# Cross attention: queries projected into four PSUM banks, and each batch's latents normed in pieces beside them

## The chip, the cores and the metric

The kernel runs on one core of one Trainium2 chip. The metric is the device time of one execution in microseconds (us). TensorE (PE in the profile) does the matrix products and transposes, VectorE (DVE) and ScalarE (ACT) the elementwise work and what leaves PSUM, GpSimd (POOL) some elementwise work beside them, SyncE (SP) the loads. PSUM has eight banks of 128 x 512 floats. Each engine runs its own queue in order; engines wait for one another on semaphores.

## The reference

```
x = x + xattn(ctx_1024, layernorm(x), mask)     # 16 heads of 64; each batch's 4096 context rows, and its own 256 latents
x = x + attn(layernorm(x))                      # linear attention
for i in range(6):                              # six layers
    x = local_attention(shift(x)) + x
    x = ffn(shift(x)) + x

xattn:  lat = layernorm(latents) * g2 + b2      # latents are already a layernorm of x: two norms in a row
        q = lat @ Wq;  k, v = split(concat(layernorm(ctx) * g1 + b1, lat) @ Wkv)
        w = softmax(where(mask, q k^T / 8, -max));  out = (w v) @ Wout
```

`x` is 4 x 256 x 256, `ctx_1024` 4 x 4096 x 256. Only the first part, the cross attention, is touched.

## The kernel before, in words

The cross attention goes through a sequence of **steps**. A step takes 256 rows of keys: a chunk of the context, or the batch's own latents. There are four batches ("turns"). The first step is the latents of batch 1, written out by hand. Then comes, for each turn, a loop over those chunks that the mask leaves anything of (`batch(turn)`; the chunks are found on the chip, and the loops branch on a word of bits), and behind it, for turns 1 to 3, `change(turn)`: the step over the latents of the next batch, in which the outputs of the finished batch are also normalised, projected through `Wout` and added to `x` (`add_x`).

Float32 products that have to be exact are done with three products of split operands, so each projection leaves PSUM twice: ACT copies the high part (`queries_out`, `keys_out`), and DVE subtracts to get the low part (`queries_low`, `keys_low`). In one step:

- `project_q` (only with latents): the queries of the new batch, in four quarters `j` of two pairs of heads, each one PSUM bank wide. Before, quarter `j` goes to bank `PROJ + j % 2`, so that quarters 2 and 3 wait until DVE's `queries_low` has read quarters 0 and 1 (`q_done`). Banks 0 and 1 are PROJ, 2 and 3 SCORE, 4 and 5 TURN, 6 and 7 OUT.
- `keys`: four quarters again, through PROJ and PROJ + 1; quarter 0 waits for the bank's last reader, quarters 2 and 3 for `keys_low` of quarters 0 and 1. Between them PE transposes probabilities of the step before (`turn_probs`).
- `scores`, one pair of heads at a time, two pairs in flight; DVE's `minima` adds the mask's bias and takes each row's minimum, which frees the banks (`s_read`). After pairs 3 and 7 `running` updates the running minimum, ACT computes `drops` and then the exponentials `exps` of four pairs.
- `values`: the values of the 256 rows, in four quarters, which DVE copies out (`values_out`).
- `prepare_next`: DVE norms the next chunk (`norm`: two instructions of statistics, two that aggregate them, one add of epsilon; POOL takes the power -1/2 in `root`; two that subtract and multiply), PE transposes it (`turn_next`), and DVE writes it out in parts (`input_next`).

The latents of a batch are two norms in a row of two tiles of 128 rows, kept in `y_all`; `turn_lat` transposes them on PE and waits for `lats_done`. Before, batches 1 and 2 are normed in the first step, and 3 and 4 together in `rest_of_latents`, inside `change(1)`, behind `keys_low` of quarters 0 and 1 and ahead of `prepare_next` and `keys_low` of quarters 2 and 3. POOL splits the value half of `Wkv` (L1154) once batch 2's latents are done, by its wait for `lats_done` to be 2.

Lines: `project_q` matmuls are L430, `keys` L449, `scores` L477, `values` L490, the transposes of the chunk L410 and of the latents L417; `norm` is L802 to L810, `queries_low` L874, `keys_low` L885, `minima` L894; ACT's copies are L674 (queries) and L680 (keys), `drops` L693, `exps` L698.

Of the kernel before, what the change touches and what calls it, by code (L numbers as in the profile page):

```python
# [24 lines left out]
P = 128  # L25
# [209 lines left out]
def cross_attention(k):  # L235
# [5 lines left out]
    with ExitStack() as ctx:  # L241
# [63 lines left out]
        VALUES, FIRST_VALUES = (PROJ, PROJ + 1, SCORE, SCORE + 1), (PROJ, PROJ + 1, PROJ, PROJ + 1)  # L305
# [44 lines left out]
        def _(sp):  # L350
# [12 lines left out]
            begin_at(sp, 4, (q_full, q_high, q_done, fin_full, fin_done))  # L363
# [35 lines left out]
        def _(pe):  # L399
# [13 lines left out]
            def turn_lat(turn, bank):  # L413
                pe.wait_ge(lats_done, min(turn, 3))
# [6 lines left out]
            def project_q(u, turn):  # L421
                pe.wait_ge(lat_done, turn)
                pe.wait_ge(v_done, u - 8)
                for j in range(4):
                    if j >= 2:
                        pe.wait_ge(q_done, turn * 4 + j - 1)
                    for i in range(2):
                        pair = 2 * j + i
                        for kk in range(KD):
                            ins = pe.matmul(ps[:, PROJ + j % 2, i * T:(i + 1) * T], wq[:, kk, pair * P:(pair + 1) * P],  # L430
                                            latT[:, kk, :], start=kk == 0, stop=kk == KD - 1)
                    ins.then_inc(q_full, 1)
# [23 lines left out]
            def lat_keys(u, turn, last=None):  # L456
                keys(u, latT_parts[turn % 2], lambda j: pe.wait_ge(q_done, turn * 4 + 3 + j), last, turn - 1)
# [6 lines left out]
            def scores(u, pair, banks=PAIR_SCORE):  # L464
# [4 lines left out]
                if pair == 1:  # L469
# [107 lines left out]
            lat_keys(U, 1)  # L577
            pe.wait_ge(layer_rows_in, 16 * KINDS)
# [3 lines left out]
            for pair in range(PAIRS):  # L582
                scores(U, pair, FIRST_SCORE)
                if pair == 1:
                    pe.wait_ge(layer_cols_done, 1)
                    turn_next(U, attended(pe, 0) > 0)
                if pair == 3:
                    values(U, (0, 1), latT_parts[1])
            for j in (2, 3):
                pe.wait_ge(v_done, U + 4 * (j - 1))  # L590
                values(U, (j,), latT_parts[1], FIRST_VALUES)
            pe.wait_ge(s_read, 2 * U)
            pe.wait_ge(inT_done, pe.snap(uc_reg))
            turn_lat(2, TURN)
            pe.wait_ge(v_done, 2 * U)
# [61 lines left out]
        def _(act):  # L657
# [12 lines left out]
            def queries_out(u, turn):  # L670
                act.wait_ge(s_full, u)
                for j in range(4):
                    act.wait_ge(q_full, turn * 4 + j + 1)
                    act.activation(qT[:, HIGH, 2 * j:2 * j + 2, :], ps[:, PROJ + j % 2, :].rearrange("p (g n) -> p g n", g=2),  # L674
# [77 lines left out]
            for j in range(4):  # L752
                keys_out(U, j)
            for part in range(2):
# [37 lines left out]
        def _(dve):  # L792
# [6 lines left out]
            def norm(ch, src, dst, ln, tiles):  # L799
# [8 lines left out]
                dve.tensor_scalar(var[:, 0:len(tiles)], mv[:, 0:len(tiles), 1], EPS, None, ALU.add).then_inc(ln_var, 1)  # L808
                dve.wait_ge(ln_rstd, ln + 1)
# [3 lines left out]
            def latents(ln, tiles):  # L813

                *_, last = norm(chain, lambda t: k.x[:, t, :], lats, ln, tiles)
                chain.link(last)
                *_, last = norm(chain, lambda t: lats[:, t, :], lats, ln + 1, tiles)
                last.then_inc(lats_done, 1)

            dve.wait_ge(x0_in, 16)  # L820
# [48 lines left out]
            def queries_low(turn, js=range(4)):  # L869

                for j in js:
# [3 lines left out]
                                             in0=ps[:, PROJ + j % 2, :].rearrange("p (g n) -> p g n", g=2),  # L875
# [63 lines left out]
            def prepare_next(more):  # L939
                with dve.If(more):  # L940
                    uc, ln = dve.snap(uc_reg), dve.snap(ln_reg)
                    ch = Chain(dve, dve_step, dve.snap(step_reg))
                    dve.wait_ge(ctx_in, uc + U)
                    hold(dve, dve_held)
                    for ins in norm(ch, lambda t: ctx_raw[:, t, :], xn, ln, range(KT)):
                        ins.then_inc(xn_ready, U // KT)
                    dve.reg_add(uc_reg, uc_reg, U)
                    dve.reg_add(ln_reg, ln_reg, 1)
                    done(ch)

# [26 lines left out]
            queries_low(1, (0,))  # L977
            dve.wait_ge(x_in, 16)
            second = range(TT, 2 * TT)
            *_, last = norm(chain, lambda t: k.x[:, t, :], lats, 2, second)  # L980
            chain.link(last)
            queries_low(1, (1, 2))
            *_, last = norm(chain, lambda t: lats[:, t, :], lats, 3, second)
# [1653 lines left out]
```

## Time and profile before

| what | value |
|---|---|
| time, median of 3 runs | 2179.26 us (2178.26 to 2181.72) |
| the profiled execution's own time | 2178.05 us |
| its span, first to last instruction | 2176.2 us |
| mean granted TensorE clock | 0.987 of full |
| PE / DVE / ACT / POOL busy | 2078.6 / 1705.7 / 1358.6 / 508.8 us |
| first step, from the start to ACT's first copy of the next step's keys | 67.98 us |
| the three changes, from the bias memset to the end of `add_x` | 62.71, 51.22 and 51.23 us |

The shares of busy time are averages over the whole kernel, of which the cross attention is about the first third. A stage is read by its own waits: the timeline gives instructions in order of start with the idle time ahead of each, and what released it.

### The profile page before, as it was taken

The page shows a single profiled execution, that of the slowest core. Times are in us where ns is not written, and L with a number is a line of the kernel's source. Part 1 is how long each engine was busy: PE and PEld are TensorE (multiplying, and loading weights), DVE is VectorE, ACT ScalarE, POOL GpSimd, SP SyncE. Part 2 cuts the span into 40 slices and gives each one's busy share as a digit, 9 for nine tenths or more (in the row PEclk, how much of TensorE's full clock was granted, in tenths as well). Part 3 has the DMA queues.
Part 4 walks back from the last instruction along what each step waited for, and adds up shares of the span by engine and source line. Part 5 has one row for each costly group of instructions (what it writes and reads, how often), then busy time and mean ns, then how long its engine had stood idle before and what let it go on. Part 6 is the DMA issues. An engine that isn't in the chain of part 4 may idle for free.

```text
span 2176.2 us, 50521 instructions
## 1 busy us (share of the span) xinstructions
PE 2078.6 (96%) x16872; PEld 1706.4 (78%) x16872; DVE 1705.7 (78%) x4850; ACT 1358.6 (62%) x3948; POOL 508.8 (23%) x292
## 2 busy tenths in 40 slices
PE   5999899999998998999999999999999999999988
PEld 4787687787786676888888888888888888888877
DVE  6787778678676487888888888888889888988882
ACT  2776557657665245676667666766667666766652
POOL 2111110110011332232223222232223222322220
PEclk9999999999999999999999999999999999999989
DMA  3000000000000400021012011201120111011000
GB/s 118 7 11 1 6 7 5 6 8 5 6 26 0 155 11 13 14 71 28 24 46 70 14 33 52 71 14 33 52 72 13 34 52 49 26 33 52 14 13 20
DMA packets 47053, 69.96 MB, mean 32 GB/s; under 512 B 9157, under 2 KB 33781, under 8 KB 46581
## 3 DMA queue, kind: packets, MB, share of 16 engines
q1 hardware_dynamic: 44469, 62.21, 9.5%
q10 hardware_dynamic: 2368, 4.98, 0.6%
q8 instruction: 122, 2.00, 0.4%
q14 instruction: 94, 0.77, 0.1%
HBM read 50.54 MB, written 1.05 MB: 24 GB/s over the span
## 4 chain that ended last, share of the span: by engine, by line
PE 54%; DVE 4%; issue 3%; DMA 2%; ACT 2%; POOL 1%; SPq 0%; DVEq 0%; ACTq 0%; POOLq 0%
PE ps_loc L1624 17%; PE ps_loc L1730 9%; PE ps_loc L1701 6%; PE ps_loc L1740 4%; PE ps_loc L1674 4%; PE ps_loc L1663 4%; PE ps_loc L1690 4%; PE ps_loc L1643 3%; DMA late<-y_all 2%; POOL rnorm L2531 1%; PE ps_loc L1284 1%; DVE w_low L2145 1%; DVE norm L2153 1%; ACT prob_loc L1953 1%; DVE prob_loc L2220 0%
## 5 line engine op out<-in xcount | busy, mean ns | idle before, releaser
L2531 POOL TENSOR_TENSOR rnorm<-norm_floor,half_loc 128x32 f32<-128x32 f32 x48 | 300.4, 6258 | 587.4 <-DVE norm_floor L2156 463.7
L1624 PE MATMUL ps_loc<-w_high,xT 128*128 128x512 f32 x1152 | 380.4, 411 | 0.7 <-ACT qk L1932 0.6
L1953 ACT ACTIVATE prob_loc<-prob_loc,top_loc 128x128 f32<-128x128 f32 x768 | 298.5, 398 | 45.0 <-DVE top_loc L2220 43.0
L1730 PE MATMUL ps_loc<-xnT_loc,w 128*128 128x256 f32 (+1 forms) x1056 | 252.6, 385 | 2.6 <-DVE kT_loc L2288 1.5
L698 ACT ACTIVATE prob<-prob,new_top 128x256 f32<-128x256 f32 x512 | 252.1, 495 | 0.0
L1624 PEld LDWEIGHTS ps_loc<-w_high,xT 128*128 128x128 f32 x1152 | 204.3, 189 | 50.8 <-issue 9.3
L2220 DVE CUSTOM_DVE_ANT_0 prob_loc<-ps_loc,const,rnorm 128x128 f32<-128x128 f32 x768 | 218.6, 344 | 28.9 <-PE ps_loc L1663 27.4
L1945 ACT ACTIVATE qT_loc<-ps_loc 128x512 f32<-128x512 f32 x96 | 57.4, 598 | 286.1 <-PE ps_loc L1643 286.1
L1624 PE MATMUL ps_loc<-w_low,xT 128*128 128x512 f32 x576 | 227.8, 395 | 0.0
L1730 PEld LDWEIGHTS ps_loc<-xnT_loc,w 128*128 128x128 f32 (+1 forms) x1056 | 190.7, 189 | 29.1 <-DVE kT_loc L2288 2.8
L894 DVE CUSTOM_DVE_ANT_0 prob<-ps_cross,bias 128x256 f32<-128x256 f32 x512 | 184.7, 420 | 22.8 <-PE ps_cross L477 12.3
L1701 PE MATMUL ps_loc<-wo,qT_loc 128*128 128x256 f32 x768 | 169.8, 379 | 1.3 <-ACT qT_loc L1967 1.3
L1701 PEld LDWEIGHTS ps_loc<-wo,qT_loc 128*128 128x128 f32 x768 | 145.8, 190 | 21.6 <-issue 1.4
L1122 POOL TENSOR_TENSOR o<-o,alpha 128x1024 f32<-128x1024 f32 x32 | 61.0, 1906 | 430.5 <-DVE o L933 331.7
L1953 ACT ACTIVATION_READ_ACCUMULATOR prob_loc<-prob_loc,top_loc 128x1 f32 x768 | 150.9, 196 | 0.0
L1960 ACT ACTIVATE pT<-ps_loc 128x512 f32<-128x512 f32 x192 | 114.0, 594 | 50.0 <-PE ps_loc L1674 37.6
L502 PE MATMUL ps_cross<-const,prob 128*128 128x128 f32 x1024 | 139.7, 279 | 3.2 <-issue 1.9
L1674 PE MATMUL ps_loc<-const,prob_loc 128*128 128x128 f32 x768 | 123.8, 284 | 11.8 <-DVE prob_loc L2236 9.6
L2236 DVE TENSOR_TENSOR prob_loc<-prob_loc,total_loc 128x512 f32<-128x512 f32 x192 | 132.6, 691 | 2.7
L502 PEld LDWEIGHTS ps_cross<-const,prob 128*128 128x128 f32 x1024 | 111.5, 141 | 26.0 <-issue 14.9
L1624 PEld LDWEIGHTS ps_loc<-w_low,xT 128*128 128x128 f32 x576 | 108.4, 188 | 26.9
L477 PE MATMUL ps_cross<-kT,qT 64*128 64x256 f32 x1024 | 107.6, 303 | 18.3 <-DVE kT_low L885 12.1
(204 smaller groups left out, 4417.2 us busy)
## 6 DMA issues: line engine op xcount, KB each, us to landing
w_raw<-in_ffn_Wqkv_dram SPq DMA_DIRECT2D x24, 512.0 KB, 5.3
w_raw<-in_ffn_Wqkv_dram SPq DMA_DIRECT2D x24, 256.0 KB, 4.1
wo<-in_ffn_Wo_dram SPq DMA_DIRECT2D x24, 256.0 KB, 3.8
v_mid<-v_even SPq DMA_DIRECT2D x24, 256.0 KB, 3.3
v_mid<-v_odd SPq DMA_DIRECT2D x24, 256.0 KB, 3.7
w<-in_ffn_W_dram SPq DMA_DIRECT2D x12, 341.0 KB, 4.7
w<-in_ffn_W_dram SPq DMA_DIRECT2D x6, 640.0 KB, 5.0
ctx_raw<-in_ctx_dram SPq DMA_DIRECT2D x12, 256.0 KB, 2.7
```

Of the source, the lines that this page charges most:

```text
L502: ins = pe.transpose(ps[:, TURN + t, (i * TT + lt) * P:(i * TT + lt + 1) * P], prob[:, lt, 2 * pair + i, t * P:(t + 1) * P], k.ident)
L698: ins = act.activation(prob[:, t, h, :], prob[:, t, h, :], ACT.Exp, bias=new_top[:, t, h:h + 1], scale=-1.0, accum_out=chunk_sum[:, t, h:h ...
L894: ins = dve.tensor_tensor_reduce(out=prob[:, t, h, :], in0=ps[:, banks[pair % 2] + i, t * CHUNK:(t + 1) * CHUNK], in1=key_bias, scale=1.0, ...
L1624: ins = pe.matmul(ps[:, DENSE + j % 2, :], xT[:, px, kk, t * P:(t + 1) * P], wqkv[pw][:, kk, col:col + 512], start=kk == 0 and n == 0, sto ...
L1674: ins = pe.transpose(ps[:, TURN, at:at + P], prob[:, 2 * (pair % RING) + i, t, :], k.ident)
L1701: ins = pe.matmul(ps[:, WIDE_OUT, t * D:(t + 1) * D], oT[:, pair, t * P:(t + 1) * P], wo[:, pair, :], start=pair == 0, stop=pair == PAIRS - 1)
L1730: ins = pe.matmul(ps[0:n, DENSE + m % 2, part * T:(part + 1) * T], w1[:, kk, col:col + n], xnT[:, kk, :], start=kk == 0, stop=kk == KD - 1)
L1953: ins = act.activation(pr, pr, ACT.Exp, bias=top[:, h, t:t + 1], scale=-1.0, accum_out=total[:, h, t:t + 1])
L1960: act.activation(pT[:, pair % 2, :, :, :].rearrange("p i t q -> p (i t q)"), ps[:, TURN, :], ACT.Copy).then_inc(pT_done, 2)
L2220: ins = dve.tensor_tensor_reduce(out=prob[:, 2 * (pair % RING) + e, t, :], in0=ps[:, bank, cols], in1=band, scale=rnorm[:, b % 2, t, h:h + ...
L2236: dve.tensor_tensor(pr, pr, by, ALU.mult).then_inc(p_done, 2)
L2531: pool.tensor_tensor(rnorm[:, b % 2, t, :], norm2_floor[:, :], half[:, :], ALU.pow).then_inc(rnorm_done, 8)
```

## The change

Four edits, all in the cross attention:

1. `project_q` writes quarter `j` to bank `PROJ + j` (four banks). Its quarters no longer wait for `q_done`; quarter 2 waits until the last step's values are copied out (`v_done`). The keys' quarters 0 and 1 wait for the low queries 0 and 1, and `scores` for all four.
2. `norm` is cut into `moments` (up to the add of epsilon) and `normal` (the wait for POOL and the two instructions behind it), so that other work can stand between.
3. `rest_of_latents` is gone. `change(1)` norms batch 3 and `change(2)` batch 4, in pieces among `queries_low` and `keys_low`; POOL's `root` calls follow.
4. The first step is reordered: batch 2's norm among `queries_low` and `keys_low`; `minima` of pairs 0 and 1 ahead of the chunk's norm; values 0 and 1 on PE right behind the scores of pair 1, and copied out by ACT; values 2 and 3 in the SCORE banks behind all scores.

```
 project_q:
-    if j >= 2:
-        pe.wait_ge(q_done, turn * 4 + j - 1)
+    if j == 2:
+        pe.wait_ge(v_done, u)
-    ins = pe.matmul(ps[:, PROJ + j % 2, ...
+    ins = pe.matmul(ps[:, PROJ + j, ...
 lat_keys:
-    keys(u, latT_parts[turn % 2], lambda j: pe.wait_ge(q_done, turn * 4 + 3 + j), last, turn - 1)
+    keys(u, latT_parts[turn % 2], lambda j: pe.wait_ge(q_done, turn * 4 + j - 3), last, turn - 1)
+    pe.wait_ge(q_done, turn * 4)
 first step, PE:
+    scores(U, 0, FIRST_SCORE)
+    scores(U, 1, FIRST_SCORE)
+    for j in range(2):
+        pe.wait_ge(k_done, U + 4 * (j + 3))
+        values(U, (j,), latT_parts[1])
     pe.wait_ge(layer_rows_in, 16 * KINDS)
...
+    first_more = attended(pe, 0) > 0
+    scores(U, 2, FIRST_SCORE)
+    scores(U, 3, FIRST_SCORE)
+    pe.wait_ge(layer_cols_done, 1)
+    turn_next(U, first_more)
+    for pair in range(4, PAIRS):
         scores(U, pair, FIRST_SCORE)
...
+    pe.wait_ge(s_read, U + 2 * (PAIRS - 1))
+    pe.wait_ge(v_done, U + 8)
+    values(U, (2, 3), latT_parts[1])
 first step, ACT, behind keys_out:
+    for j in range(2):
+        act.wait_ge(v_full, U + 4 * (j + 1))
+        act.activation(v[:, 0, j * 512:(j + 1) * 512], ps[:, VALUES[j], :], ACT.Copy).then_inc(v_done, U // 4)
 change(turn), DVE:
-    queries_low(turn + 1)
-    keys_low(u, (0, 1))
-    if turn == 1:
-        rest_of_latents()
+    if turn + 2 <= B:
...
+        moments(ch, x_tile, tiles)
+        queries_low(turn + 1, (0, 1))
+        *_, ready = normal(x_tile, lats, ln, tiles)
+        ch.link(ready)
+        queries_low(turn + 1, (2,))
+        moments(ch, lat_tile, tiles)
+        queries_low(turn + 1, (3,))
+        keys_low(u, (0,))
+        *_, ready = normal(lat_tile, lats, dve.snap(ln + 1), tiles)
+        ready.then_inc(lats_done, 1)
+        keys_low(u, (1,))
...
+    else:
+        queries_low(turn + 1)
+        keys_low(u, (0, 1))
     prepare_next(bits > 0)
     keys_low(u, (2, 3))
```

The order of DVE's queue in `change(1)`, from the memset of the running minimum to the next chunk's norm. Line numbers shift by the edits (L874, L885 and L802 before are L887, L898 and L809 after). Before:

```order
L1052 MEMSET top 128x32
...
L874 SCALAR_TENSOR_TENSOR qT<-ps_cross,qT 128x512 [waits q_high] x4
...
L885 TENSOR_TENSOR kT_low<-ps_cross,kT 128x512 [waits k_high]
...
L802 BN_STATS stats<-x_all 128x6 x4
...
L808 TENSOR_SCALAR var<-mv 128x4 [waits cross_dve_step]
...
L810 TENSOR_SCALAR y_all<-x_all,mv,rstd 128x256 [waits ln_rstd]
...
L802 BN_STATS stats<-y_all 128x6 [waits cross_dve_step]
...
L810 TENSOR_SCALAR y_all<-y_all,mv,rstd 128x256 [waits ln_rstd]
...
L802 BN_STATS stats<-ctx_raw 128x6 [waits ctx_in]
```

and of the change:

```order
L1075 MEMSET top 128x32
...
L809 BN_STATS stats<-x_all 128x6 x2
...
L815 TENSOR_SCALAR var<-mv 128x2 [waits cross_dve_step]
L887 SCALAR_TENSOR_TENSOR qT<-ps_cross,qT 128x512 [waits q_high] x2
...
L820 TENSOR_SCALAR y_all<-x_all,mv,rstd 128x256 [waits ln_rstd]
...
L887 SCALAR_TENSOR_TENSOR qT<-ps_cross,qT 128x512 [waits q_high,cross_dve_step]
L809 BN_STATS stats<-y_all 128x6 x2
...
L887 SCALAR_TENSOR_TENSOR qT<-ps_cross,qT 128x512 [waits q_high]
...
L898 TENSOR_TENSOR kT_low<-ps_cross,kT 128x512 [waits k_high]
...
L820 TENSOR_SCALAR y_all<-y_all,mv,rstd 128x256 [waits ln_rstd]
...
L809 BN_STATS stats<-ctx_raw 128x6 [waits ctx_in]
```

Four tiles normed in one piece behind the second `keys_low` became two tiles, whose pieces stand ahead of and between the low queries and keys.

PE's queue in the first step, from the last quarter of the keys on. Before:

```order
L449 MATMUL ps_cross<-latT_parts,wkv 128x256 [waits k_done]
...
L579 MATMUL ps_cross<-const,layer_rows 128x96 [waits layer_rows_in]
L477 MATMUL ps_cross<-kT,qT 128x256 [waits v_done,s_read,k_done,words_in]
...
L336 TENSOR_LOAD dense_word [waits layer_cols_done]
...
L410 MATMUL ps_cross<-const,xn 128x128 [waits pT_done,xn_ready]
...
L490 MATMUL ps_cross<-wkv,latT_parts 128x512 [waits w_split]
```

and of the change:

```order
L478 MATMUL ps_cross<-kT,qT 128x256 [waits v_done,s_read,k_done,q_done]
...
L491 MATMUL ps_cross<-wkv,latT_parts 128x512 [waits w_split,k_done]
...
L585 MATMUL ps_cross<-const,layer_rows 128x96 [waits layer_rows_in]
L336 TENSOR_LOAD dense_word [waits words_in]
...
L478 MATMUL ps_cross<-kT,qT 128x256 [waits s_read,k_done]
...
L410 MATMUL ps_cross<-const,xn 128x128 [waits pT_done,xn_ready]
```

The values (L490, now L491), with their wait for the split weights, moved from behind the chunk's transpose (L410) to ahead of the transpose of the layers' rows, the load of the mask word and the scores of pair 2.

POOL's queue in the first step is as it was: the four roots, the wait for the second latents, the two splits of the value weights. What it waits for (`lats_done`) now comes from another place of DVE's queue.

## Rows read from the trace of the kernel before

**Rows 1.** the page: engine, busy us, share of span, instructions; then the chunk loads

```profile
PE 2078.6 (96%) x16872; PEld 1706.4 (78%) x16872; DVE 1705.7 (78%) x4850; ACT 1358.6 (62%) x3948; POOL 508.8 (23%) x292
...
ctx_raw<-in_ctx_dram SPq DMA_DIRECT2D x12, 256.0 KB, 2.7
```

**Rows 2.** changes 1-3: length, busy us of PE, PEld, DVE, ACT, POOL; clock, DMA

```profile
215.84:278.55 62.71, 51.38 (x386) 42.92 (x387) 43.27 (x139) 28.39 (x89) 7.48 (x9) 0.92 0.02 6
393.94:445.16 51.22, 49.34 (x386) 40.94 (x387) 36.67 (x113) 28.11 (x88) 5.47 (x7) 1.00 0.02 7
560.36:611.59 51.23, 49.38 (x386) 41.03 (x387) 36.59 (x113) 28.31 (x89) 5.47 (x7) 1.00 0.02 7
```

**Rows 3.** one stretch after PE's stop in the first change

```profile
238.90:243.90 5.00, 4.92 (x32) 4.37 (x34) 2.87 (x17) 1.19 (x2) 0.00 (x0) 0.50 0.19 52
```

**Rows 4.** timeline, first change: start, us, engine, line, op, [idle <-releaser]

```profile
225.25 1.39 DVE L802 BATCH_NORM_STATS2 stats<-x_all 128x6 f32<-128x256 f32 x4
...
238.98 0.80 PE L477 MATMUL ps_cross<-kT,qT 64*128 64x256 f32 x4 [9.65 <-DVE kT_low L885]
```

**Rows 5.** timeline, second change

```profile
389.56 3.72 PE L430 MATMUL ps_cross<-latT,wq 128*128 128x256 f32 x16 [0.92 <-DVE v L915]
...
393.94 0.27 DVE L1051 MEMSET bias<- 128x256 f32 x1 [4.50 <-issue]
...
394.38 1.29 DVE L874 SCALAR_TENSOR_TENSOR qT<-ps_cross,qT 128x512 fp32r<-128x512 f32 x2
...
395.12 3.72 PE L430 MATMUL ps_cross<-latT,wq 128*128 128x256 f32 x16 [1.84 <-DVE qT L874]
...
398.62 3.32 PE L449 MATMUL ps_cross<-latT_parts,wkv 128*128 128x256 f32 x24
...
403.35 0.74 DVE L802 BATCH_NORM_STATS2 stats<-ctx_raw 128x6 f32<-128x256 f32 x2
...
404.52 0.17 DVE L808 TENSOR_SCALAR var<-mv 128x2 f32<-128x2 f32 x1
...
405.59 0.74 DVE L810 TENSOR_SCALAR xn<-ctx_raw,mv,rstd 128x256 f32<-128x256 f32 x2 [0.90 <-POOL rstd L1112]
```

**Rows 6.** timeline, first step up to its second pair of minima

```profile
24.98 1.99 PE L430 MATMUL ps_cross<-latT,wq 128*128 128x256 f32 x8 [0.35 <-DVE qT L874]
...
28.51 0.60 ACT L680 ACTIVATE kT<-ps_cross 128x512 fp32r<-128x512 f32 x1 [0.90 <-PE ps_cross L449]
...
28.88 4.74 POOL L1154 TENSOR_TENSOR wkv<-wkv_in,wkv 128x1024 fp32r<-128x1024 f32 x2 [0.85 <-DVE y_all L810]
...
37.31 0.75 DVE L802 BATCH_NORM_STATS2 stats<-ctx_raw 128x6 f32<-128x256 f32 x2 [1.43 <-issue]
...
40.36 0.42 DVE L894 CUSTOM_DVE_ANT_0 prob<-ps_cross,bias 128x256 f32<-128x256 f32 x1
...
41.73 0.42 DVE L894 CUSTOM_DVE_ANT_0 prob<-ps_cross,bias 128x256 f32<-128x256 f32 x1
```

**Rows 7.** timeline, first step from the values to its end

```profile
45.59 3.32 PE L490 MATMUL ps_cross<-wkv,latT_parts 128*128 128x512 f32 x12
...
48.18 0.21 ACT L693 ACTIVATE alpha<-drop 128x16 f32<-128x16 f32 x1 [13.13 <-DVE drop L905]
...
54.26 0.79 PE L477 MATMUL ps_cross<-kT,qT 64*128 64x256 f32 x4 [3.72 <-DVE chunk_top L894]
...
56.10 0.42 DVE L894 CUSTOM_DVE_ANT_0 prob<-ps_cross,bias 128x256 f32<-128x256 f32 x1 [0.61 <-PE ps_cross L477]
...
57.13 4.29 PE L490 MATMUL ps_cross<-wkv,latT_parts 128*128 128x512 f32 x12
...
59.98 0.22 ACT L693 ACTIVATE alpha<-drop 128x16 f32<-128x16 f32 x1 [3.72 <-DVE drop L905]
...
64.49 3.10 PE L449 MATMUL ps_cross<-inT_parts,wkv 128*128 128x256 f32 x24 [2.63 <-issue]
...
67.98 1.06 ACT L680 ACTIVATE kT<-ps_cross 128x512 fp32r<-128x512 f32 x2
```

More of the change, by code:

```diff
@@ L468, in scores @@
                     pe.wait_ge(v_done, u)
-                if pair == 1:
+                if pair == 1 and banks is PAIR_SCORE:
                     pe.wait_ge(k_done, u + U)
@@ L797, in _, with moments @@
             chain.link(dve.memset(bias[:, :], 0.0))
-            def norm(ch, src, dst, ln, tiles):
+            def moments(ch, src, tiles):
                 for i, t in enumerate(tiles):
@@ L813, in latents @@
             def latents(ln, tiles):
-                *_, last = norm(chain, lambda t: k.x[:, t, :], lats, ln, tiles)
+                moments(chain, x_tile, tiles)
+                *_, last = normal(x_tile, lats, ln, tiles)
                 chain.link(last)
-                *_, last = norm(chain, lambda t: lats[:, t, :], lats, ln + 1, tiles)
+                moments(chain, lat_tile, tiles)
+                *_, last = normal(lat_tile, lats, ln + 1, tiles)
                 last.then_inc(lats_done, 1)
+            x_tile, lat_tile, ctx_tile = (lambda t: k.x[:, t, :]), (lambda t: lats[:, t, :]), (lambda t: ctx_raw[:, t, :])
             dve.wait_ge(x0_in, 16)
@@ L976, in _ @@
             find_chunks()
-            queries_low(1, (0,))
             dve.wait_ge(x_in, 16)
             second = range(TT, 2 * TT)
-            *_, last = norm(chain, lambda t: k.x[:, t, :], lats, 2, second)
+            moments(chain, x_tile, second)
+            queries_low(1, (0, 1))
+            *_, last = normal(x_tile, lats, 2, second)
             chain.link(last)
-            queries_low(1, (1, 2))
-            *_, last = norm(chain, lambda t: lats[:, t, :], lats, 3, second)
+            queries_low(1, (2, 3))
+            keys_low(U, (0,))
+            moments(chain, lat_tile, second)
+            keys_low(U, (1,))
+            *_, last = normal(lat_tile, lats, 3, second)
             last.then_inc(lats_done, 1)
-            queries_low(1, (3,))
-            keys_low(U, range(4))
             dve.wait_ge(words_in, 1)
@@ L1089, in _ @@
             ln = dve.snap(ln_reg)
-            *_, ready = norm(ch, lambda t: k.x[:, t, :], lats, ln, range(2 * TT))
+            moments(ch, x_tile, range(2 * TT))
+            *_, ready = normal(x_tile, lats, ln, range(2 * TT))
             ch.link(ready)
```

93 lines of the change are left out of this document (48 added, 45 removed).

## The prediction

> **What bounds the kernel now.** I read the page first. PE is busy 2078.6 us of the span, and DVE 1705.7 [rows 1]: over the whole kernel PE is the bound. That says nothing of the stage that the change touches, so I went on to the stretches of the three changes. They hold the same work for PE (386 matmuls each), but the first takes 62.71 us, and the second and third 51.22 and 51.23 [rows 2]. The first has 139 DVE instructions against 113, and a mean granted clock of 0.92 against 1.00: it is the one with `rest_of_latents`.
>
> The timeline of the first change says where the 11.5 us are. DVE begins the norm of four tiles at 225.25, and PE's next scores start only at 238.98, after 9.65 us without work, released by a low key on DVE [rows 4]. Behind this stop the granted clock is 0.50, the lower level of 1.2 GHz, for some 5 us [rows 3]. So a DVE piece of work stands ahead of low keys that PE needs, and PE then runs slowly for a while: both are in the 11.5 us.
>
> In the second change PE projects two quarters of the queries at 389.56, then sits 1.84 us until DVE has read a bank at last, since DVE comes out of its loops only at 393.94, after 4.50 us of issue [rows 5]. In the first step the same kind of wait is 0.35 us at 24.98 [rows 6]. What ends the first step is ACT's queue: `drops` of the second half at 59.98, exponentials, and the next step's first key copy at 67.98, 8.0 us later; PE had begun those keys at 64.49 [rows 7], so PE is ahead there, and ACT sets the end.
>
> **Change 1.** After the change it holds what change 2 holds, the norm of one batch in pieces. So it should take the time of change 2 after, and 62.71 - 51.22 = 11.5 us go, of which the idle stop is most and the clock behind it the rest, plus what change 2 itself gains.
>
> **Change 2.** It had no latents to norm; now it has. The added DVE work is twice two tiles: statistics to epsilon from 403.35 to 404.69, 1.34, and the two that normalise, 0.74 [rows 5], together 4.2 us. Against it stand DVE's waits for PE and ACT that fall away. DVE's queue as the change orders it, from the memset at 393.94 (first work 394.3): moments 1.34 to 395.65; two low queries 1.29 to 396.95; normalise 0.74 to 397.7 (POOL's power is out 0.90 after epsilon, long before); a low query to 398.4; moments to 399.7; low query and low key 1.29 to 401.0; normalise to 401.75; low key to 402.4. What these read is there in time: the four quarters of the projection now run without the 1.84 stop, so that the keys start at 396.8 instead of 398.62, and ACT's copies, 0.60 each, come ahead of DVE. The chunk's norm then starts at 402.4 instead of 403.35 [rows 5]. I take 0.8 of these 0.95, for the register instructions between the pieces. The bounds: if the pieces are not covered at all, change 2 loses the 4.2; if PE's 1.84 comes through whole, it gains 1.8. Nearest is the DVE sum, which is made of rows. PE is ahead of it by 1.4, so DVE sets the pace.
>
> **Change 3.** No norm there, only the four banks: PE's stop of the same kind goes, 1.84 as in change 2, and DVE has nothing new. PE's queue from the projection to the first scores is one chain, so I take 1.8 (bounds 0.8 and 2.1, the DVE side).
>
> **First step.** Here much is reordered, and one wait gets worse. PE's last quarter of queries moves from 24.98 to 24.6, and ACT's first key copy from 28.51 to 28.15, out at 28.75. DVE then has low key 0 to 29.4, moments of the latents 1.34 to 30.75, low key 1 to 31.4, normalise to 32.2. That is where batch 2's latents are done now; before it was 28.8, just ahead of POOL's split of the value weights at 28.88, which waits for them. The split takes 4.74 [rows 6], so it ends at 37.0 instead of 33.6, and PE's values 0 and 1, which stood far behind it at 45.59 [rows 7], now stand right behind the scores of pair 1 (done by 34.8) and wait until 37.0. Queued behind them on PE are the transpose of the layers' rows, the word load and the scores of pairs 2 and 3, for which DVE's minima wait.
>
> DVE meanwhile: word load 1.43 [rows 6] to 33.65, low key 2, minima of pair 0 (1.37 a pair, 40.36 to 41.73 [rows 6]), low key 3, minima 1 to 37.7, the chunk's moments to about 39.4; then idle. PE: values 3.32 [rows 7] to 40.3, transpose 0.3, word load 1.0 (estimate, from the 1.43 that also holds a branch), scores of pair 2 1.0 (estimate: half of the 1.84 from 54.26 to 56.10 at the lower level [rows 7]) to 42.6. DVE: minima 2 to 44.0, normalise the chunk to 44.9, minima 3 to 46.3. From the start of a half's last two pairs to `drops` it is 3.9 now (56.10 to 59.98 [rows 7]), two pairs and 1.1: `drops` at 47.4 against 48.18 [rows 7]. Second half: minima 4 to 48.6, the chunk's parts 3.2 to 51.8 (as now behind 48.18), minima 5 to 53.1, minima 6 to 54.5. Pair 7's scores can start at 53.1, after a stop of PE of 3.4 like the 3.72 now ahead of 54.26, so again at the lower level: 1.84, minima 7 at 55.0, `drops` at 57.5 instead of 59.98 [rows 7]. ACT is done with the first half by then (47.4 + 8.0), PE reaches the next keys at about 62, and ACT ends the step 2.5 us earlier. ACT's two value copies cost nothing: it is idle between key copies and `drops` (13.13 us now [rows 7]); without this cover they would cost 1.2. Bounds: nothing at all (DVE's work is as much as before), and 4.4 (word load and lower level not paid).
>
> **The sum.** 2.5 + (11.5 + 0.8) + 0.8 + 1.8 = 17.4 us. The chunk loops between (12 loads, so 12 chunk steps [rows 1]) keep their instructions, and each step waits for the one before, so the gains should add. The profiled execution took 2178.05, 1.2 under the median of 2179.26; 17.4 off gives 2160.7 for it, and 2161.9 for the median.
>
> **The rivals.**
> *The lower clock eats the first step.* After the change PE works there in short groups with stops of 1 to 3 us from 34.8 on. What speaks for it: in this step it sits at half rate after stops now, and twelve value matmuls took 4.29 there against 3.32 [rows 7]. Then values cost 1.0 more and pair 2's scores 0.85, the first step gains 0.6, and the time is 2163.8; with values at twice 3.32 the step loses 0.8 and the time is 2165.2. Against it: stops as long as those now ahead of slow stretches are few. The Trainium skill, TensorE: Matmul & The Clock Gate, section "A second HAM failure mode: psum-queue depth-cycling", warns of this: small stops between groups of matmuls that go through PSUM banks can make the clock swing. By that rule it would be this rival; the changes, at 1.00 with stops under 2 us [rows 2], bear it out only in part.
>
> *The pieces are not hidden.* If DVE's pieces delay low queries and keys in full (4.2 in changes 1 and 2 each), it is 2.5 + 7.3 - 4.2 + 1.8 = 7.4, so 2171.9. Against it stands DVE's queue above, which ends earlier with the pieces in it.
>
> *The first step gains its upper bound*: 19.3 in all, 2160.0.
>
> *Slower.* DVE takes 4.50 us of issue to get through its loops to change 2 [rows 5], and PE 2.63 into the first loop [rows 7], with no wait named. If the longer program makes each of the 16 steps behind its branches 1.1 us longer, the 17.4 are gone, and with 1.5 it is 2185.9. The Trainium skill, Runtime: NRT & Kernel Launch, section "Instruction fetch mechanics", says that a taken branch out of the fetched window stalls the engine; no row here shows where such a window ends. Against it: the loop bodies are unchanged.
>
> *It comes to nothing*: the 17.4 are given back at a wait behind the cross attention. For it there is only that loads for later stages are under way; against it, that those stages are PE's, which is busy 96% of the span [rows 1]. Then 2179.
>
> **How the numbers follow.** Forecast 0.60, clock 0.14, pieces 0.06, upper bound 0.12, slower 0.04, nothing 0.04. Below 0.2% (4.4 us) this kernel's times, which spread over 3.5, hardly tell a change. Faster by more: 0.92; within: 0.04; slower: 0.04. The first step reaches from -1 to 4.4, changes 2 and 3 from 1.6 to 3.9 together, and runs spread by some 2 to either side: 2157.5 to 2168 holds the forecast, the clock rival and the upper bound, and leaves out the pieces.
>
> **What would show it.** Change 1: no PE stop of over 3 us between its keys and scores, a clock near 1.00, and 50 to 51 us from memset to `add_x`. Changes 2 and 3: no stop of PE inside the projection; the chunk's norm in change 2 about 8.4 after the memset instead of 9.41. First step: POOL's split from 32 to 37, PE's values right at its end, `drops` near 47.4 and 57.5, the first key copy of the next step near 65.5. Wrong would be: change 2 longer than 51.2, a second `drops` later than 60, or chunk steps longer than before.

## The result and the profile after

| | before | after |
|---|---|---|
| time, median (lowest to highest) | 2178.84 us (2178.26 to 2181.72, 4 runs) | 2159.05 us (2156.11 to 2162.01, 4 runs) |
| span of the profiled execution | 2176.2 us | 2154.2 us |
| second `drops` of the first step, and first key copy of the next | 59.98, 67.98 | 54.61, 62.60 |
| memset of the changes 1, 2, 3 | 215.84, 393.94, 560.36 | 211.93, 376.57, 541.81 |
| end of `add_x` in change 3 | 611.59 | 590.86 |
| start of the linear stage (GpSimd's memset of `lin_half`) | 719.43 | 701.17 |

The ratio is 0.9907, with a 95% interval of 0.9889 to 0.9924: 19.8 us faster, where 17.4 were forecast. PE holds the same 16872 matmuls and is busy 7 us less, the answer to [rows 1]:

```profile
PE 2071.4 (96%) x16872; PEld 1702.4 (79%) x16872; DVE 1704.6 (79%) x4850; ACT 1358.3 (63%) x3950; POOL 507.4 (24%) x294
```

The three changes, in the view of [rows 2] (length, busy us of PE, PEld, DVE, ACT, POOL; then clock and DMA):

```profile
211.93:261.64 49.71, 48.52 (x385) 40.37 (x384) 39.65 (x127) 28.39 (x89) 6.85 (x9) 1.00 0.02 7
376.57:426.63 50.06, 48.76 (x385) 40.47 (x384) 39.64 (x127) 28.47 (x89) 6.86 (x9) 1.00 0.03 7
541.81:590.86 49.05, 48.41 (x384) 40.39 (x384) 36.58 (x113) 28.31 (x89) 5.47 (x7) 1.00 0.03 7
```

The first change is now 13.0 us shorter and at full clock; its DVE instructions went from 139 to 127, and the second's from 113 to 127. The second is 1.16 shorter in spite of the norm that it took over, the third 2.18. The stretches between the changes are 114.93 and 115.18 us, against 115.39 and 115.20: the loops did not get slower.

The timeline of the first two changes (start, us, engine, line, operation, [idle <-releaser]), the answer to [rows 4, 5]:

```profile
218.92 3.00 PE L449 MATMUL ps_cross<-latT_parts,wkv 128*128 128x256 f32 x24 [0.19 <-DVE kT_low L898]
...
224.26 0.51 PE L478 MATMUL ps_cross<-kT,qT 64*128 64x256 f32 x4 [0.56 <-DVE kT_low L898]
...
372.57 7.17 PE L430 MATMUL ps_cross<-latT,wq 128*128 128x256 f32 x32 [0.96 <-DVE v L928]
...
376.57 0.27 DVE L1074 MEMSET bias<- 128x256 f32 x1 [4.16 <-issue]
...
379.58 3.07 PE L449 MATMUL ps_cross<-latT_parts,wkv 128*128 128x256 f32 x24
...
385.01 0.75 DVE L809 BATCH_NORM_STATS2 stats<-ctx_raw 128x6 f32<-128x256 f32 x2
```

PE's stop between keys and scores is 0.56, where it was 9.65. In the second change the 32 matmuls of the projection run as one group, 7.17, with no stop inside; they begin 4.0 ahead of DVE's memset, while DVE is still leaving its loops. The chunk's norm starts 8.44 after the memset (8.4 was forecast, 9.41 before).

The first step and the start of the second, the answer to [rows 6, 7]:

```profile
31.42 4.70 POOL L1195 TENSOR_TENSOR wkv<-wkv_in,wkv 128x1024 fp32r<-128x1024 f32 x2 [0.85 <-DVE y_all L820]
...
36.27 3.03 PE L491 MATMUL ps_cross<-wkv,latT_parts 128*128 128x512 f32 x12 [2.49 <-POOL wkv L1195]
39.14 0.25 PE L585 MATMUL ps_cross<-const,layer_rows 96*128 96x96 f32 x1
39.31 0.51 PE L478 MATMUL ps_cross<-kT,qT 64*128 64x256 f32 x4
...
40.48 0.42 DVE L907 CUSTOM_DVE_ANT_0 prob<-ps_cross,bias 128x256 f32<-128x256 f32 x1 [0.81 <-PE ps_cross L478]
...
44.73 0.21 ACT L697 ACTIVATE alpha<-drop 128x16 f32<-128x16 f32 x1 [4.74 <-DVE drop L918]
...
54.61 0.22 ACT L697 ACTIVATE alpha<-drop 128x16 f32<-128x16 f32 x1 [1.79 <-DVE drop L918]
...
56.51 3.07 PE L449 MATMUL ps_cross<-inT_parts,wkv 128*128 128x256 f32 x24
...
62.60 1.05 ACT L684 ACTIVATE kT<-ps_cross 128x512 fp32r<-128x512 f32 x2
...
64.03 4.53 PE L449 MATMUL ps_cross<-inT_parts,wkv 128*128 128x256 f32 x24 [3.50 <-DVE kT_low L898]
```

The split ends at 36.12 and the values start at 36.27: the new wait is there. ACT still ends the step, 5.4 us earlier. But PE now reaches the next keys at 56.51, far ahead of ACT, stops 3.50 us behind the first 24 matmuls and does the next 24 in 4.53 instead of 3.07. The granted clock of that stretch (view of windows):

```profile
64.00:69.50 5.50, 5.47 (x34) 5.31 (x34) 3.34 (x11) 2.07 (x5) 0.90 (x2) 0.69 0.07 19
```

From the first key copy to the memset of change 1 it takes 149.33 us, and took 147.86: of 5.38 us won in the first step, 3.91 arrive at the first change.

So the gain can be followed: 3.91 at the first change, 16.9 behind it (+13.0), 18.5 behind the second, 20.73 behind the third. At the linear stage it is 18.26. The 2.47 between went behind two stops of PE: 0.92 behind one of 1.91 that ends at 665.25, and 1.48 behind one of 2.15 that ends at 688.82, all of it at one product through `Wout`, which takes 5.17 us and took 3.69. After the change the windows behind the two stops are at a granted clock of 0.72:

```profile
690.28 5.17 PE L570 MATMUL ps_cross<-wout,oT 128*128 128x256 f32 x16 [0.40 <-ACT oT L752]
```

```profile
665.25:671.25 6.00, 5.72 (x32) 4.49 (x32) 0.00 (x0) 3.84 (x7) 3.05 (x5) 0.72 0.00 0
688.82:694.82 6.00, 5.60 (x22) 4.66 (x23) 4.35 (x11) 1.08 (x2) 0.69 (x1) 0.72 0.01 3
```

Before, the same two stops are there, as long (1.91 and 2.13), and the clock behind them is 1.00:

```profile
685.91:691.91 6.00, 5.35 (x40) 4.00 (x42) 0.00 (x0) 4.35 (x8) 3.05 (x5) 1.00 0.00 0
708.56:714.56 6.00, 5.60 (x32) 4.72 (x32) 4.34 (x11) 1.39 (x3) 0.70 (x1) 1.00 0.00 0
```

In the other kernels below the two stops have the same lengths, to 0.04, and the stretch from the end of change 3 to the linear stage takes 107.95 to 110.75, against 107.84 before and 110.31 in the changed kernel. What decides the clock there stays open.

From the linear stage to the end the spans of all kernels, whose code is the same there, lie between 1452.8 and 1458.7 us. That scatter, and not the change, turns the 18.26 into 22.0 over the two profiled spans (1456.8 and 1453.0 us of them lie behind this point).

### The profile page after: what moved, and what is told of

The parts are those of the page before. It is cut to its first block, busy times and chain, and to the rows that moved or that the text cites. A ratio compares the mean times of both kernels' runs of the same rounds, so it can differ in the third digit from the quotient of the medians.

```text
span 2154.2 us, 50541 instructions
## 1 busy us (share of the span) xinstructions
PE 2071.4 (96%) x16872; PEld 1702.4 (79%) x16872; DVE 1704.6 (79%) x4850; ACT 1358.3 (63%) x3950; POOL 507.4 (24%) x294
## 4 chain that ended last, share of the span: by engine, by line
PE 54%; DVE 4%; DMA 3%; issue 3%; ACT 2%; POOL 1%; SPq 0%; DVEq 0%; ACTq 0%; POOLq 0%
PE ps_loc L1665 17%; PE ps_loc L1771 9%; PE ps_loc L1742 6%; PE ps_loc L1781 4%; PE ps_loc L1715 4%; PE ps_loc L1704 4%; PE ps_loc L1731 4%; PE ps_loc L1684 3%; DMA late<-y_all 2%; POOL rnorm L2572 1%; PE ps_loc L1325 1%; DMA w_raw<-in_ffn_Wqkv_dram 1%; DVE w_low L2186 1%; DVE norm L2194 1%; ACT prob_loc L1994 1%
## 5 line engine op out<-in xcount | busy, mean ns | idle before, releaser
L1994 ACT ACTIVATE prob_loc<-prob_loc,top_loc 128x128 f32<-128x128 f32 x768 | 298.4, 398 | 44.9 <-DVE top_loc L2261 42.6
L1781 PE MATMUL ps_loc<-w,kT_loc 128*128 128x256 f32 x552 | 123.1, 379 | 0.0
```

The lines of the kernel that those rows point to most:

```text
L1781: ins = pe.matmul(ps[:, FFN_OUT, t * D:(t + 1) * D], uT[:, m, t * P:(t + 1) * P], w2[:, m, :], start=m == 0, stop=m == FM - 1)
L1994: ins = act.activation(pr, pr, ACT.Exp, bias=top[:, h, t:t + 1], scale=-1.0, accum_out=total[:, h, t:t + 1])
```

## The experiments

Theory: the gain has three sources, the norm taken out of change 1 and hidden in pieces, the four banks, and the first step. Rivals: the banks alone, or the move alone without the pieces, do it all; the first step does nothing. Times are medians, with the ratio to the kernel before on the same chip.

**The banks alone** (`banks_only`): the kernel before with edit 1.

```
-    ps[:, PROJ + j % 2, ...        # project_q, queries_out, queries_low
+    ps[:, PROJ + j, ...
     rest_of_latents()
```

> The kernel before with the four PSUM banks alone; the first step's order and the norm of four tiles in change 1 are as before. If the stop in change 1 comes from the norm of four tiles at one place, it stays: PE still sits 9 to 10 us, and change 1 goes from 62.7 only to about 60.5; changes 2 and 3 come to about 49 us from 51.2, as the third change after; first key copy of the second step near 67. Time about 2172 (7 us below before). If the banks are what freed change 1, it comes to about 50, and the time to about 2161.

2173.24 us, ratio 0.9964 (0.9950 to 0.9978). Windows of its three changes:

```profile
215.54:275.91 60.37, 50.25 (x385) 42.14 (x384) 43.29 (x139) 28.49 (x89) 7.49 (x9) 0.92 0.02 6
391.30:440.18 48.88, 48.22 (x384) 40.17 (x383) 36.69 (x113) 28.12 (x89) 5.48 (x7) 1.00 0.02 7
555.36:604.45 49.09, 48.43 (x385) 40.41 (x384) 36.60 (x113) 28.34 (x89) 5.47 (x7) 1.00 0.02 7
```

Each change is 2.1 to 2.3 us shorter, the first too: PE's stop inside the projection (1.84 in change 2) and a little more. The first change keeps its clock of 0.92 and its long stop between keys and scores, 9.66 where it was 9.65:

```profile
236.60 0.80 PE L478 MATMUL ps_cross<-kT,qT 64*128 64x256 f32 x4 [9.66 <-DVE kT_low L886]
```

**The norm at once** (`norm_at_once`): the changed kernel, with `rest_of_latents` back in change 1.

```
-    if turn + 2 <= B: ... pieces ...
+    queries_low(turn + 1)
+    keys_low(u, (0, 1))
+    if turn == 1:
+        rest_of_latents()
```

> The changed kernel with the norm of batches 3 and 4 put back into change 1 in one piece, behind low keys 0 and 1; banks and first step as changed. By the theory that this norm is the largest term, change 1 goes back to about 60.5 with a PE stop of 9 to 10 us, change 2 to about 49, time about 2169 (10 above the changed kernel). If the banks and the first step carry the gain, it stays near 2160.

2170.00 us, ratio 0.9957 (0.9943 to 0.9971).

```profile
214.25:274.02 59.77, 49.64 (x385) 41.67 (x384) 43.27 (x139) 28.50 (x89) 7.49 (x9) 0.91 0.02 6
389.38:438.23 48.85, 48.19 (x383) 40.13 (x383) 36.68 (x113) 28.12 (x88) 5.48 (x7) 1.00 0.03 7
```

The long stop of change 1 is back with the norm:

```profile
235.33 0.80 PE L478 MATMUL ps_cross<-kT,qT 64*128 64x256 f32 x4 [9.66 <-DVE kT_low L898]
```

Against the changed kernel: change 1 takes 10.1 more, change 2 takes 1.2 less. That is the price and the yield of moving the norm: DVE's 4.2 us in change 2 cost 1.2.

**One batch in each change, but in one piece** (`one_piece`), at the place of `rest_of_latents`:

```
     queries_low(turn + 1)
     keys_low(u, (0, 1))
+    if turn + 2 <= B:
+        moments, normal (x); moments, normal (latents)
```

> The changed kernel with one batch normed in each of changes 1 and 2, but in one piece behind low keys 0 and 1, where the four tiles stood before. By the theory that the pieces are hidden in waits of DVE, one piece costs its whole length, 2 x (1.34 + 0.9 + 0.74) = 6.0 us: changes 1 and 2 about 55 us each instead of 50, more if PE's clock falls; time about 2169 to 2172. If only the split by batches matters and not the cutting, both stay near 50 and the time near 2159.

2171.61 us, ratio 0.9965 (0.9952 to 0.9977): as slow as with the norm at once. Its second change, from PE's timeline and the windows:

```profile
402.50 0.79 PE L478 MATMUL ps_cross<-kT,qT 64*128 64x256 f32 x4 [5.88 <-DVE kT_low L898]
```

```profile
214.00:270.21 56.21, 49.67 (x385) 41.64 (x384) 40.39 (x127) 28.45 (x89) 6.86 (x9) 0.94 0.02 6
385.13:442.57 57.44, 51.10 (x385) 42.90 (x384) 40.30 (x127) 28.57 (x89) 6.85 (x9) 0.91 0.02 6
```

The same DVE work in one piece stops PE for 5.88, and the clock falls behind the stop (0.50 from 402 to 408). Moved but not cut up, the norm costs change 2 more (48.85 to 57.44) than it saves in change 1 (59.77 to 56.21).

**The pieces with two banks** (`two_banks`): the changed kernel with `PROJ + j % 2` and its waits.

> The changed kernel with the queries projected into two banks again (quarters 2 and 3 wait for low queries 0 and 1), pieces and first step kept. If the banks are what lets the pieces hide, the pieces now push the low queries back and PE with them: changes 1 and 2 about 52 us each instead of 49.7 and 50.1, change 3 back to 51.2 from 49.1; the first step about 1 later. Time about 2166, 7 above the changed kernel. If the pieces fit into DVE's waits without the banks too, changes 1 and 2 stay at 50 and only change 3 loses 2: about 2161.

2168.21 us, ratio 0.9961 (0.9946 to 0.9976).

The second half of the projection in change 1, here and in the kernel before:

```profile
213.66 5.39 PE L430 MATMUL ps_cross<-latT,wq 128*128 128x256 f32 x16 [2.94 <-DVE qT L886]
```

```profile
217.02 3.72 PE L430 MATMUL ps_cross<-latT,wq 128*128 128x256 f32 x16 [1.63 <-DVE qT L874]
```

The first two changes of this kernel:

```profile
211.09:265.58 54.49, 50.98 (x386) 42.18 (x387) 39.93 (x127) 28.37 (x89) 6.86 (x9) 0.97 0.02 6
380.52:435.17 54.65, 51.06 (x386) 42.21 (x387) 40.01 (x127) 28.47 (x89) 6.85 (x9) 0.97 0.02 7
```

With two banks the projection waits for low queries that now stand behind `moments`: the stop grows from 1.63 to 2.94 in change 1 and from 1.84 to 3.20 in change 2, and the 16 matmuls behind it take 5.39 and 5.41 against 3.72 [rows 5]. So the pieces are hidden only because PE has the banks to run ahead. Changes 1 and 2 are 4.6 to 4.8 longer than in the changed kernel (2 had been expected), and the banks are worth twice there what they are alone. Change 3, which norms nothing, is only 2.15 longer (51.20).

**The old first step** (`old_first`): the changed kernel with the first step of before.

> The changed kernel with the order of the first step as before (banks and pieces in the changes kept). By the theory the first key copy of the second step goes back to about 67 from 62.6; at the memset of change 1 the loss is 3.9, or 2.5 as predicted; the changes stay at 49.7, 50.1 and 49.1. Time 2161.5 to 2163. If the reordering was eaten by a lower PE clock behind it, the time stays at 2159.

2159.55 us, ratio 0.9908 (0.9891 to 0.9924): not to be told from the changed kernel, where 2161.5 to 2163 had been expected. In its trace the first key copy comes at 66.27 (62.60 in the changed kernel) and the memset of change 1 at 214.03 (211.93). Of 3.7 us at the key copy 2.1 reach the memset. That the trace shows; in the time it can't be seen.

`banks_only` and `norm_at_once` are a second pair that differs by the order of the first step alone: the key copy comes at 67.71 and 63.72, the memset at 215.54 and 214.25, and the ratios, 0.9964 and 0.9957, are within each other's intervals. So the reordering is worth 1.3 to 2.1 at the first change by two pairs of traces, and no time shows that it is worth anything. The rest of the 3.91 is in `old_first` already, which has the four banks and the old order: its memset comes 1.81 ahead of the kernel before. In `banks_only`, with the same first step, 0.30 of that is left; there 24 of the step's key matmuls run at the lower clock (4.63 us from 29.42, against 3.10 in `old_first`).

Four kernels hold the same first step word for word, yet its first `drops` come at 44.73 (changed kernel), 45.84 (`norm_at_once`), 45.72 (`one_piece`) and 45.98 (`filler`, below). In the last three PE's values behind the new wait run at the lower clock, as here in `norm_at_once`, 4.46 against 3.03:

```profile
35.87 4.46 PE L491 MATMUL ps_cross<-wkv,latT_parts 128*128 128x512 f32 x12 [2.50 <-POOL wkv L1192]
```

**Work for PE in the new stop** (`filler`): the changed kernel, with 16 matmuls at the end of the first step whose results nobody reads.

```
     turn_lat(2, TURN)
+    pe.wait_ge(s_read, 2 * U)
+    for n in range(16):
+        pe.matmul(ps[:, OUT, :], latT_parts[1][:, HIGH, 0, 0:P], wkv[:, HIGH, 0, INNER:INNER + 512], start=True, stop=True)
```

> The changed kernel with 16 extra matmuls of 512 columns on PE, into a bank that nobody reads, at the end of the first step ahead of the next step's keys, so that PE does not stop for 3.5 us while ACT ends the exponentials. If the lower clock after that stop gives part of the first step's gain back, then the stretch from the first key copy (62.6) to change 1's memset goes from 149.3 (150.4 and 150.5 in two other kernels with this first step) to about 147.8, as in the kernels with the old first step; time about 2157.5. If the clock has nothing to do with it, the stretch stays at 149.3 or more and the time at 2159 or up to 2 above.

2156.33 us, ratio 0.9903 (0.9887 to 0.9920). The window of the second step's start:

```profile
65.00:70.00 5.00, 5.00 (x45) 4.83 (x46) 3.20 (x11) 3.03 (x6) 0.90 (x2) 1.00 0.03 7
```

The clock is 1.00, 0.66 in that window of the changed kernel, and the stretch from key copy to memset is 148.30, not 149.33. In the four kernels with these matmuls (here and below) it is 147.77 to 148.30; in six with the new first step and without them 149.28 to 150.53. The seventh is `two_banks`: it stops for 3.04, its clock stays at 1.00, and it takes 147.80. So the second step's 1 to 2.8 us go with the clock behind PE's stop, and where the 16 matmuls were tried, 1.0 to 1.6 come back with it. Why the clock stayed up there and fell behind stops of 2.85 (`norm_at_once`) to 4.14 (`split_after`) stays open. Here the 1.0 does not reach the memset (212.33, against 211.93): the first step lost 1.4 at its own lower clock (key copy 64.03).

**GpSimd's split out of PE's way** (`split_first`, `split_after`, `split_early`). The new wait of PE, 2.49 at 36.27, is for a split that stands behind batch 2's latents. Three places ahead of them:

```
     root(0), root(1)
+    split                             # split_first
+    wait for VectorE's split; split   # split_after
     root(2)
+    split                             # split_early
     root(3)
-    wait lats_done 2; split
```

> The changed kernel with POOL's split of the value weights ahead of its roots for batch 2's latents, without the wait for them. If that split holds PE's values in the first step (2.49 us of PE idle released by POOL), the values start near 34 instead of 36.3, the second drops come at about 52.3 instead of 54.6 and the next step's first key copy at about 60.3 instead of 62.6. How much is left at change 1's memset is open: 2.3 if all, 0.5 or nothing if PE's lower clock in the second step takes it. Rival: POOL and DVE split at the same time from 16 us on and hold each other up, by up to 2.35 us on DVE's side, and the first step is no shorter. Time 2157 to 2159.

> The changed kernel, but GpSimd splits the value half of the weights ahead of the roots of batch 2's norm, and only once VectorE has finished its own split (two instructions, 2.35 us, done at 18.3 in the changed kernel). In the run that put GpSimd's split first without this wait, the two splits lay beside each other and took 6.02 and 6.67 us. Theory (the two hold each other up when both read SBUF at once): VectorE's split is back at about 2.4 us, GpSimd's takes 4.7 to 5 us from about 18.4 to 23.3, VectorE's search for the chunks starts at 18.9 instead of 22.6, and what follows on VectorE stands about 1 us ahead of that run: second minima at about 38.2, drops at about 42.5, the first key copy of the next step at about 60.4 (61.3 in that run, 62.6 in the changed kernel). Time 0.5 to 1 us below that run's 2154, unless the clock in the second step takes it. Rival (the long VectorE split there has another cause, a late load of the weights or ACT's copies): VectorE's split stays at 6 us or more.

> The changed kernel, but GpSimd splits the value half of the weights between the two roots of batch 2's norm: behind VectorE's own split and behind its search for the chunks (done at 20.6 in the changed kernel), from about 22.7 to 27.4 us. In the two runs that split earlier, the VectorE instructions with two operands in SBUF that lay beside the split took up to 2.3 us more each (a subtraction of 1x64 took 1.73 and 2.28 instead of 0.21), and the first key copy of the next step was at 61.33 and 61.36. Theory (only those are held up, each by one whole GpSimd instruction): beside the split now lie low queries, which read one operand from PSUM, and the two instructions that normalise the tiles, which read the large operand alone; all keep their 0.69 and 0.73. Then values start at about 33.7 on PE, second minima at about 38.2, drops at about 42.6, the first key copy at about 60.4, and the memset of the first change at about 209.8; the time is 0 to 1 us below the 2154 to 2156 of the earlier splits. Rival (any VectorE instruction that reads and writes SBUF alone can be held up): the two that normalise take 2 us or more together instead of 0.73, low queries 2 and 3 come later, and the first key copy is at 61.3 or later.

| | time (ratio, interval) | `drops` 1 | key copy | memset 1 | end of change 3 |
|---|---|---|---|---|---|
| changed kernel | 2159.05 (0.9907, 0.9889 to 0.9924) | 44.73 | 62.60 | 211.93 | 590.86 |
| `split_first` | 2154.07 (0.9886, 0.9869 to 0.9902) | 43.47 | 61.33 | 210.69 | 589.73 |
| `split_after` | 2156.01 (0.9885, 0.9868 to 0.9901) | 43.48 | 61.36 | 210.64 | 589.61 |
| `split_early` | 2156.24 (0.9896, 0.9879 to 0.9912) | 44.58 | 62.46 | 211.75 | 590.75 |
| `split_filler` | 2155.15 (0.9898, 0.9881 to 0.9914) | 43.54 | 61.42 | 209.20 | 588.16 |
| `split_after_filler` | 2154.66 (0.9886, 0.9869 to 0.9902) | 43.41 | 61.29 | 209.13 | 588.06 |
| `split_early_filler` | 2154.68 (0.9891, 0.9874 to 0.9907) | 43.39 | 61.27 | 209.04 | 588.05 |

In each the values stand right behind the scores of pair 1, without the stop. Yet the key copy comes at most 1.3 us earlier, where I had expected 2.2 to 2.3: something on DVE is late each time, wherever the split stands. In `split_first`:

```profile
15.53 6.02 POOL L1192 TENSOR_TENSOR wkv<-wkv_in,wkv 128x1024 fp32r<-128x1024 f32 x2 [5.02 <-ACT wkv L672]
...
15.97 6.67 DVE L993 TENSOR_TENSOR wkv<-wkv_in,wkv 128x1024 fp32r<-128x1024 f32 x2
```

in `split_after`:

```profile
18.47 4.65 POOL L1193 TENSOR_TENSOR wkv<-wkv_in,wkv 128x1024 fp32r<-128x1024 f32 x2 [7.92 <-DVE wkv L993]
...
18.91 0.21 DVE L845 TENSOR_REDUCE any_count<-any_row 1x4 f32<-1x64 f32 x1 [0.52 <-DMA any_row<-chunk_any]
19.16 1.73 DVE L846 TENSOR_TENSOR any_row<-any_row,const 1x64 f32<-1x64 f32 x1
20.92 2.28 DVE L847 TENSOR_TENSOR any_below<-const,any_count 1x64 f32<-1x64 f32 x1
23.23 0.21 DVE L849 TENSOR_TENSOR any_below<-any_below,const 1x64 f32<-1x64 f32 x1
```

and in `split_early`:

```profile
21.88 1.28 DVE L887 SCALAR_TENSOR_TENSOR qT<-ps_cross,qT 128x512 fp32r<-128x512 f32 x2
...
22.71 4.77 POOL L1193 TENSOR_TENSOR wkv<-wkv_in,wkv 128x1024 fp32r<-128x1024 f32 x2
...
23.07 4.55 DVE L820 TENSOR_SCALAR y_all<-x_all,mv,rstd 128x256 f32<-128x256 f32 x2
```

In `split_first` the four splits take 7.1 us in all (15.53 to 22.64), which is the sum of 4.70 and 2.35 for each pair alone: one after the other. In `split_after` a multiplication of 64 numbers (L846) takes 1.73, until GpSimd's first instruction is over (18.47 + 2.33 = 20.80), and the comparison behind it (L847) 2.28, until its second is (23.12). So in these traces the two engines do not share a rate: VectorE stands still until a GpSimd instruction is over. My expectation that the two splits alone disturb each other was wrong, and so was the next, that an instruction with one large operand is safe: the two that normalise take 4.55 instead of 0.73 in `split_early`, as the rival there had it. A reduction (0.21 at 18.91 in `split_after`) and the low queries that read PSUM (1.28 for two in `split_early`) keep their time. The Trainium skill, SBUF — State Buffer, section "Who interferes with whom", states this: VectorE with two inputs in SBUF, or in a mode that takes both ports (`tensor_scalar` can), shares a port pair with GpSimd, and the first to issue keeps it for its whole instruction. The trace agrees in all three places; which ports or which mode an instruction uses no trace shows. Behind the latents, where the change leaves the split, DVE's work beside it are low keys and minima, which read PSUM, and they keep their 0.69 and 0.42.

In `split_early` the lower clock takes nearly all that the earlier split gives. Its first step and that of `split_early_filler` are the same up to the 16 matmuls, with 4.55 and 4.56 for the two that normalise, yet its key copy is 1.2 later: behind a stop of 1.78 the second half of its keys runs at the lower clock, 4.62 us, where the other takes 1.69 and 1.68 for the same 24 matmuls behind a stop of 1.67.

```profile
29.60 4.62 PE L449 MATMUL ps_cross<-latT_parts,wkv 128*128 128x256 f32 x24 [1.78 <-DVE kT_low L898]
```

**Both** (`split_filler`, `split_after_filler`, `split_early_filler`): an earlier split and the 16 matmuls.

> Both edits: POOL's split first, and the 16 extra matmuls. If the two add, the first key copy comes near 60.3 and change 1's memset near 208.1 instead of 211.9; time about 2155, the best of these. If the split brings nothing, as the run with the extra matmuls alone.

> The same, with 16 matmuls behind the last transposes of the first step, whose results nobody reads, so that PE doesn't stand still ahead of the second step. Theory (PE's stop of some 3.5 us behind a group costs clock in the second step): granted clock 1.00 from 64 to 70, and from the first key copy to the first change's memset about 148 instead of 149.3 us; with the first key copy at 60.4 to 61.0 the memset of the first change is at about 208.7, against 211.93 in the changed kernel, and the time is some 3 us below the changed kernel's 2159 where the gain lasts to the end, 2153 to 2156. Rival (the stretch behind the first step depends on something else): 149 us or more with the fillers too.

> The same, with the 16 matmuls behind the last transposes of the first step, whose results nobody reads. Theory: granted clock 1.00 from 64 to 70, about 147.9 us from the first key copy to the first change's memset (as in the other runs with these matmuls: 148.30, 147.78, 147.84), so the memset at about 208.4 and the time about 2153, 1 us below the other runs with an earlier split. Rival (a shorter first step is given back by the clock or a wait in the second): memset at 209.1 or later, and no difference from the other two.

The two add up in the trace: the memset of change 1 comes 2.7 to 2.9 us earlier than in the changed kernel, and so does the end of change 3 (2.7 to 2.8). The expected 208.1, 208.7 and 208.4 were missed by 1.1, 0.4 and 0.6, since the key copies were 0.9 to 1.1 late. The times come from different chips, so the ratios, each to the kernel before on the same chip, are what can be compared: all six of the table lie below the changed kernel's 0.9907, by 0.0009 to 0.0022 (2 to 5 us), but each interval overlaps its interval. They are probably faster by what the trace shows; no single one is shown to be.

## Why the prediction was right

The direction and the mechanisms held, and the largest term, change 1, came out largest; the sum was 2.4 short of the median's gain. That nearness is in part luck: the terms together came to 20.7 at the end of change 3, 3.3 over the forecast, and 2.5 of them went again behind it, which the sum did not have.

- **Change 1**, 12.3 forecast, 13.0 measured. `norm_at_once` gives the norm's move 10.1 of it, and the banks the rest (2.3 alone). The clock is back at 1.00.
- **Change 2**, 0.8 forecast, 1.16 measured: the DVE queue in the order of the sum, 8.44 for 8.4 to the chunk's norm, though its parts differ by some tenths that cancel (the first `moments` took 1.72, not 1.34). Taken apart, the banks give 2.3 and the pieces take 1.2.
- **Change 3**, 1.8 forecast, 2.18 measured, just over its upper bound of 2.1; the banks alone give 2.14.
- **First step**, 2.5 forecast; 5.38 at its end, over its upper bound of 4.4, and 3.91 at the first change, both from one pair of traces; the runs with the old and the new order give the reordering 1.3 to 2.1 of it. Right were the split from 31.4 to 36.1 (32.3 to 37.0 forecast), the values at its end, and a stop ahead of the last pair with the lower clock behind it (2.55, forecast 3.4). Mis-sized was the term "word load 1.0 (estimate...)": PE goes from the transpose at 39.14 to the scores at 39.31, so nothing of it shows on PE. With the values at 3.03 instead of 3.32 and the split 0.9 earlier, the second minima stood at 40.48, forecast for 42.6, and both `drops` came 2.7 to 2.9 early.
- **What the sum left out**: PE at the next keys at 56.51, not "about 62", so that its stop ahead of ACT's copies costs 1.5 of clock in the second step (the fillers give 1.0 to 1.6 back). And 2.5 lost between change 3 and the linear stage, at the lower clock behind two stops that are as long before; why the clock fell there stays open.
- **The clock rival** is true as a mechanism, at another size: in three of four runs the values behind the new wait ran at the lower clock, which cost 1.0 to 1.25 at `drops`, and the first step still ended earlier than with the old order. Its second figure leaves out a term: with the values at twice 3.32 and the 0.85 of pair 2's scores the step would lose 1.7, not 0.8, and the time be 2166.1, which the stated range holds too. The rule that the prediction cited for it (small stops between groups of matmuls make the clock swing; the Trainium skill, TensorE: Matmul & The Clock Gate, the section on depth-cycling of the PSUM queue) is borne out in the first step (granted clock 1.00 from 38 to 46, 0.50 from 50 to 55, 1.00 from 55 to 60), and not in the changes, at 1.00.
- **The rival of pieces not hidden** is what `two_banks` and `one_piece` show, changes of 54.5 to 57.4: it would have held without the banks or without the cuts.
- **Slower** by longer loops falls: 114.93 and 115.18 between the changes.

## What to carry to other kernels

Here work of an engine off the bound was nearly free only where the bound engine could run past it: cut such work into pieces shorter than the lead, and give the lead its buffers first; either half without the other lost most of the gain. When a wait goes, look where the engine stops next: a stop just ahead of a long group can be paid twice, as idle time and as clock (the clock fell behind some stops of 1.8 to 4.1 us and stayed up behind others, the longest of them 3.04). Before moving GpSimd work earlier, look which VectorE instructions it will lie beside, since the small ones can be held as long as the large ones.

## What was not expected of the hardware

- A multiplication and a comparison of 1x64 on VectorE took 1.73 and 2.28 us instead of 0.21, and two normalising instructions 4.55 instead of 0.73, beside two GpSimd subtractions of 128x1024 that themselves kept their 4.65 to 4.77. Only where VectorE's instructions were as large did GpSimd pay too (6.02).
- Sixteen matmuls for nothing made the stretch behind them 1.0 to 1.6 us shorter (149.29 to 147.77 from `split_early` to `split_early_filler`, 149.33 to 148.30 from the changed kernel to `filler`).
- The load of a mask word and its branch, 1.13 of issue on VectorE (1.43 before), left no gap in TensorE's work where the values stood ahead of it. Before, where it waits for the copy of the layers' columns, TensorE's next transposes start 1.28 behind that copy (40.44 to 41.72).
